# Cross-interaction ranking tower: which tiles take small tables by lookup, and where two banks of picks stand

## The chip, the cores and the metric

One core of one Trainium2 chip. The metric is device time in microseconds of one execution; the median of three runs is given. Everything is float32.

## The reference

For each of 1024 samples, 39 embedding rows of 16 numbers are looked up (`ids`, `tbl_0` to `tbl_38`; 18 tables have 1000 or 1250 rows, the others 12,500 or 125,000). Two layers of cross interactions follow, then three dense layers.

```python
e = jnp.stack([tbl_0[ids[:, 0]], ..., tbl_38[ids[:, 38]]], axis=1)
X0 = inputs; Xi = inputs; res = []
for W in weights:                                   # W0 [39*39, 128], W1 [39*128, 128]
    z = jnp.einsum('bmd,bnd->bdmn', X0, Xi)
    Xi = jnp.einsum('bdp,po->bod', z.reshape(z.shape[0], z.shape[1], M0 * Xi.shape[1]), W)
    res.append(Xi)
z = jnp.sum(jnp.concatenate(res, axis=1), axis=-1)
h = jnp.concatenate([z, dense_ctx], axis=1)
h = jnp.maximum(h @ W_top1 + b_top1, 0.0)
h = jnp.maximum(h @ W_top2 + b_top2, 0.0)
y = h @ W_top3
```

## The kernel before

The batch is cut into 8 tiles of 128 samples, and a tile into 4 chunks of 32 samples. A chunk has 7 steps.

**Rows of a tile.** The row of a big table comes by an indirect DMA of GpSimd, one for each table and tile (line 337), into one of two buffers `rows_sb` (even and odd tiles). A small table can be *looked up* instead. Its rows lie in SBUF in blocks of ten. ScalarE computes how far the sample's id lies from each block's middle (`far`, line 521), VectorE turns that into a 0/1 mask (`small_hot`, line 358), TensorE multiplies mask by table and so picks the block (`pick_blocks`, line 769, three tables to a bank of PSUM), and VectorE selects the row of the block (`small_select`, lines 368 to 384: four instructions, the last but one counts `block_masked`). A tile looks up its first `looked_up(t)` tables and gathers the others: 18 in tile 0, 12 (`HOT`) in tile 1, 6 (`HOT_LATER`) from tile 2 on.

**Turning the rows.** VectorE repeats the rows (`first_repeat`, line 405, for tile 0; `repeat`, line 417, for the others, at step (2, 3), which is chunk 2, step 3, of the tile before), TensorE transposes them (`turn_rows`, line 639, at (2, 3) and (2, 4) of the tile before; for tile 0 ahead of the loop), ScalarE and VectorE copy them to `s_sb`, and SyncE's DMAs make from it the shifted operands `a_sb` and `b_sb` of each chunk (lines 302, 306).

**The loop.** For each chunk and step VectorE multiplies two operands (`product`, line 438, a ring of 7 results `z_sb`), TensorE weighs the product into `acc` (`weigh`, line 658, 8 recorded matmuls, two banks `acc[0]`, `acc[1]` in turn). After the chunk's first weighing TensorE does the pair sums of the chunk before (`pair_sums`, line 687, into the four banks `wide`), which need `x1g_sb` from ScalarE (line 554) and `xd_sb` from VectorE (`diagonals`, line 447, at step 1 of the odd chunks); ScalarE copies them to `g_sb` (line 561). The second layer's sums over `g_sb` (line 703) and the dense layers of the tile before are spread over the steps. In tile 0 the steps hold the context products instead (line 787).

**Where a tile's lookups stand.** TensorE picks tile t+1's banks in tile t at the steps `PICK_AT` into `wide`, VectorE selects at `SELECT_AT`. For tile 1 it is different: its four banks are picked ahead of the loop, after tile 0's transposes, and selected at `FIRST_SELECT_AT`, in chunks 0 and 1. `pair_sums` writes into `wide` and so waits until the selects have read it.

**Order.** Each engine runs its list in order. SyncE's list starts with the ids of samples, tile 0's small ids broadcast to 128 partitions (1152 KB), the constants and the 18 small tables (line 272), then the other ids, the identity, the weights, and last tile 1's small ids (line 289). VectorE's list before the loop: `small_hot(0)`, six selects, cast of the ids (line 482), `first_repeat`, `small_hot(1)`, two copies to `s_sb` (line 488), `fold_weights` (lines 392, 394). The tiles `rest_tables`, `small_ids_sb`, `far_sb`, `early_hot` and `w0_other` share their memory with `b_sb` and `g_sb`, which are written only later.

## Time and profile before

| | |
|---|---|
| median of 3 runs | 448.02 us (446.31 to 450.99) |
| profiled execution | 449.18 us, span 447.4 us |
| granted clock of TensorE, mean | 0.973 |
| TensorE busy | 409.3 us (91%) |
| VectorE busy | 223.8 us (50%) |
| ScalarE busy | 138.6 us (31%) |
| GpSimd busy | 258.0 us (58%), done after about 350 us |
| GpSimd gathers | 246 |

The span runs from the first to the last instruction of the slowest core; the execution's time holds a little more around it. Busy shares are means over stages with different limits. A gather's busy time on GpSimd is its issue; its rows land later.

### The profile page before, as it was taken

What the parts mean: (1) busy time and instruction counts of PE and PEld (TensorE: products, weight loads), DVE (VectorE), ACT (ScalarE), POOL (GpSimd) and SP (SyncE); (2) the same over time, 40 slices, a digit from 0 to 9 for tenths busy, and PEclk for the clock granted to TensorE, in tenths of its full rate; (3) what the DMA queues carried; (4) which work ended last, traced back from release to release, by engine and by line L of the source; (5) the groups of instructions that cost most, each with busy time, mean ns of one, the idle gap of its engine ahead of it and who ended that gap; (6) DMA issues with size and microseconds to landing.
All of it is one profiled execution on the core that took longest, in us unless ns stands there. A gap on an engine that the chain in (4) does not pass through costs nothing.

```text
span 447.4 us, 9880 instructions
## 1 busy us (share of the span) xinstructions
PE 409.3 (91%) x4132; PEld 388.8 (87%) x4132; DVE 223.8 (50%) x373; ACT 138.6 (31%) x254; POOL 258.0 (58%) x250
## 2 busy tenths in 40 slices
PE   0628799899899999999999999999999999999987
PEld 0628587799899999989999999999999999999976
DVE  0754945267555483548445654547354834534111
ACT  3020132542433324232233243333423222322321
POOL 6777777787787777777777777777770000000000
PEclk9956989999999999999999999999999999999989
DMA  5725689978366624664177606762465317440000
GB/s 164 181 66 150 194 231 261 257 229 235 96 194 205 194 72 124 213 194 135 53 217 205 191 8 201 224 183 58 126 208 169 116 59 237 158 152 1 1 1 0
DMA packets 46527, 66.72 MB, mean 149 GB/s; under 512 B 9540, under 2 KB 17712, under 8 KB 46355
## 3 DMA queue, kind: packets, MB, share of 16 engines
q1 hardware_dynamic: 38507, 63.91, 46.1%
q0 software_dynamic: 7872, 2.03, 4.0%
q8 instruction: 32, 0.52, 0.5%
q10 hardware_dynamic: 104, 0.16, 0.2%
q14 instruction: 12, 0.10, 0.1%
HBM read 12.39 MB, written 0.00 MB: 28 GB/s over the span
## 4 chain that ended last, share of the span: by engine, by line
PE 70%; POOL 19%; issue 7%; DMA 2%; DVE 1%; ACT 1%; DVEq 0%
PE acc L658 35%; POOL rows_sb L337 19%; PE top_ps L703 13%; PE wide L687 6%; PE top_ps L725 3%; PE wide L639 2%; PE xg_ps L703 2%; PE wide L769 2%; PE xg_ps L669 2%; PE top_ps L716 1%; PE top_ps L715 1%; DMA rows_sb<-in_tbl,ids_sb 1%; DVE h_sum L455 1%; ACT h_sb L570 1%; PE top_ps L734 1%
## 5 line engine op out<-in xcount | busy, mean ns | idle before, releaser
L337 POOL DMA_INDIRECT rows_sb<-in_tbl,ids_sb x246 | 257.8, 1048 | 76.9 <-issue 74.7
L658 PE MATMUL acc<-w_sb,z_sb 117*128 117x128 f32 (+1 forms) x1792 | 234.3, 279 | 1.0 <-DVE z_sb L438 0.9
L658 PEld LDWEIGHTS acc<-w_sb,z_sb 117*128 117x128 f32 (+1 forms) x1792 | 215.4, 193 | 10.3 <-DVE z_sb L438 4.8
L438 DVE TENSOR_TENSOR z_sb<-b_sb,a_sb 117x512 f32<-117x512 f32 x192 | 129.2, 691 | 105.7 <-PE acc L658 83.5
L561 ACT COPY g_sb<-wide 128x320 f32<-128x320 f32 x124 | 74.4, 752 | 63.5 <-PE wide L687 62.1
L703 PE MATMUL top_ps<-g_sb,w_sb 128*128 128x128 f32 x546 | 72.2, 275 | 0.0
L703 PEld LDWEIGHTS top_ps<-g_sb,w_sb 128*128 128x128 f32 x546 | 66.5, 192 | 0.0
L554 ACT COPY x1g_sb<-acc 128x512 f32<-128x512 f32 x32 | 18.8, 587 | 71.9 <-PE acc L658 71.4
L687 PE MATMUL wide<-xd_sb,x1g_sb 32*128 32x80 f32 x1024 | 36.3, 278 | 3.2 <-issue 1.9
L687 PEld LDWEIGHTS wide<-xd_sb,x1g_sb 32*128 32x128 f32 x1024 | 31.5, 186 | 7.4 <-issue 2.0
L438 DVE TENSOR_TENSOR z_sb<-s_sb,a_sb 78x512 f32<-78x512 f32 x32 | 21.9, 686 | 29.9 <-DMA a_sb<-s_sb 20.0
L639 PE MATMUL wide<-ident_sb,rows_sb 128*124 128x128 f32 x128 | 18.4, 293 | 13.6 <-DVE rows_sb L405 11.6
L639 PEld LDWEIGHTS wide<-ident_sb,rows_sb 128*124 128x124 f32 x128 | 16.7, 190 | 14.8 <-issue 11.8
L547 ACT COPY s_sb<-wide 124x512 f32<-124x512 f32 x30 | 16.1, 591 | 28.1 <-PE wide L639 28.1
L384 DVE TENSOR_REDUCE rows_sb<-block_sb 128x48 f32<-128x480 f32 x22 | 21.2, 965 | 0.8
L769 PE MATMUL wide<-hot_tables,hot_sb 125*128 125x161 f32 (+1 forms) x96 | 17.6, 331 | 0.9 <-DVE s_sb L488 0.9
L725 PE MATMUL top_ps<-h_sb,wt_sb 128*128 128x128 f32 x112 | 15.4, 280 | 2.1 <-ACT h_sb L570 1.8
L769 PE MATMUL wide<-hot_tables,early_hot 125*128 125x161 f32 (+1 forms) x24 | 5.5, 408 | 12.5 <-DVE early_hot L358 12.5
L769 PEld LDWEIGHTS wide<-hot_tables,hot_sb 125*128 125x128 f32 (+1 forms) x96 | 15.8, 216 | 1.2 <-issue 1.2
L725 PEld LDWEIGHTS top_ps<-h_sb,wt_sb 128*128 128x128 f32 x112 | 13.6, 191 | 3.2 <-ACT h_sb L570 2.7
L769 PEld LDWEIGHTS wide<-hot_tables,early_hot 125*128 125x128 f32 (+1 forms) x24 | 5.2, 279 | 12.5 <-DVE early_hot L358 12.5
L417 DVE COPY rows_sb<-rows_sb 128x1248 f32<-128x1248 f32 x7 | 6.2, 885 | 19.4 <-DMA rows_sb<-in_tbl,ids_sb 19.4
(72 smaller groups left out, 197.3 us busy)
## 6 DMA issues: line engine op xcount, KB each, us to landing
b_sb<-s_sb SPq DMA_DIRECT2D x192, 234.0 KB
a_sb<-s_sb SPq DMA_DIRECT2D x94, 78.0 KB
rows_sb<-in_tbl,ids_sb POOLq DMA_INDIRECT x246
hot_ids_sb<-in_hot_ids SPq DMA_DIRECT2D x6, 384.0 KB
small_ids_sb<-in_small_ids SPq DMA_DIRECT2D x1, 1152.0 KB, 6.1
wt_sb<-in_wt SPq DMA_DIRECT2D x2, 512.0 KB
hot_ids_sb<-in_hot_ids SPq DMA_DIRECT2D x1, 768.0 KB
hot_tables<-in_tbl SPq DMA_DIRECT2D x8, 78.1 KB
```

Source lines behind the costliest of these rows:

```text
L337: nc.gpsimd.indirect_dma_start(rows_sb[:, u, f * DIM:(f + 1) * DIM], None, tables[f], bass.IndirectOffsetOnAxis(ap=ids_sb[:, t, f:f + 1], ...
L384: nc.vector.tensor_reduce(rows_sb[:, t % 2, fields.start * DIM:fields.stop * DIM].rearrange("p (f d) -> p f d", d=DIM), block_sb[:, :, :, ...
L438: nc.vector.tensor_tensor(z_sb[0:rows, slot, :], shifted, a_sb[0:rows, q % 2, :], ALU.mult).then_inc(z_ready, 1)
L547: nc.scalar.copy(s_sb[:, t % 2, :, DS * n:DS * (n + 1)], wide[n][0:HEIGHT, :].rearrange("r (d b) -> r b d", d=DS)).then_inc(s_ready, 1)
L554: nc.scalar.copy(x1g_sb[:, c % 2, :, :], acc[c % 2][:, :].rearrange("p (g n) -> p g n", g=GROUPS)).then_inc(x1g_ready, 1)
L561: nc.scalar.copy(kept_samples(c)[:, r], summed(r)).then_inc(g_ready, 1)
L639: last = nc.tensor.transpose(wide[n][0:HEIGHT, k * TILE:(k + 1) * TILE], rows[:, DS * n + k, :], ident_sb[:, :])
L658: last = nc.tensor.matmul(acc[c % 2][:, g * OUT:(g + 1) * OUT], z_sb[0:rows, slot, g * 128:(g + 1) * 128], w0_sb[0:rows, s, :], start=(s = ...
L687: last = nc.tensor.matmul(wide[r][:, g * PAIR * EXT:(g + 1) * PAIR * EXT], x1g_sb[part, c % 2, g, :], xd_sb[part, c % 2, g, :, :].rearrang ...
L703: last = nc.tensor.matmul(bank[:, 0:TILE], w1_sb[:, m, :], g_sb[:, t % 2, m, :], start=(m == 0), stop=(m == FIELDS - 1))
L725: last = nc.tensor.matmul(top_ps[:, k * TILE:(k + 1) * TILE], wt2_sb[:, n, k * 128:(k + 1) * 128], h1_sb[:, n, :], start=(n == 0), stop=(n ...
L769: last = nc.tensor.matmul(bank[:, j * WIDTH:(j + 1) * WIDTH], hot[0:lines[f], f * TILE:(f + 1) * TILE], small_table(f), start=True, stop=True)
```

## The change

The table counts become a list, `LOOKED_UP`: tile 1 looks up all 18 small tables instead of 12 and tile 2 12 instead of 6; the others stay at 6. Gathers of these tables are dropped, six in tile 1 and six in tile 2, so 234 are left.

- Tile 1's small ids are loaded by a second DMA into `small_ids_sb`, right behind the small tables, once ScalarE has read tile 0's. `far(1)` and `small_hot(1)` use tile 0's buffers `far_sb` and `early_hot`; `far(1)` moves ahead on ScalarE, and `small_hot(1)` on VectorE ahead of `first_repeat`, behind a wait for tile 0's picks.
- The first two banks of tile 1 are picked into `acc[0]` and `acc[1]` ahead of tile 0's transposes, and selected after `fold_weights`, ahead of the first product. The first weighing into each waits for that.
- Tile 1's other four banks are picked at (1, 2) to (1, 5) of tile 0, selected at (2, 0), (2, 1) and twice at (2, 2). Tile 2's four banks have the same places in tile 1. The picks ahead of the loop behind the transposes, and the selects in chunks 0 and 1 of tile 0, are gone.
- A gap in memory puts `rest_tables` and `early_hot` under the part of `g_sb` that odd tiles use.

```diff
-HOT, HOT_LATER = 12, 6
+LOOKED_UP = [18, 18, 12, 6, 6, 6, 6, 6]
+PICKED_FIRST = 2
+HOT = max(LOOKED_UP[2:])
...
-PICK_AT = [(1, 2), (1, 3)]
+PICK_AT = [(1, 2), (1, 3), (1, 4), (1, 5)]
 HOT_AT = (0, 3)
-SELECT_AT = [(2, 0), (2, 1)]
-FIRST_SELECT_AT = [(0, 1), (0, 3), (0, 5), (1, 0)]
+SELECT_AT = [(2, 0), (2, 1), (2, 2), (2, 2)]
...
+            early_sbuf("ahead_of_odd_tiles", [128, EARLY_GAP])
+            rest_tables = early_sbuf("rest_tables", [128, small - HOT, WIDTH])
...
+        def picked_first(t):
+
+            return PICKED_FIRST if t == 1 else 0
+
+        def selected_by_chunks(t, k):
+
+            return picked_first(t) + k < looked_up(t) // PER_BANK
...
+            def first_small_ids(t):
+
+                sp.dma_start(small_ids_sb[:, :], small_ids[t:t + 1, :].to_broadcast([128, small * TILE])
+                             ).then_inc(small_ids_in, 16)
...
+            first_small_ids(0)
             sp.dma_start(consts_sb[:, :], consts).then_inc(consts_in, 16)
             for f in range(small):
                 sp.dma_start(small_table(f)[:, 0:BLOCK * DIM], tables[f].rearrange("(p h) d -> p (h d)", h=BLOCK)
                              ).then_inc(small_in[f // PER_BANK], 16)
+            sp.wait_ge(far_ready, 1)
+            first_small_ids(1)
             sp.dma_start(ids_sb[:, 1:, :], by_sample[:, 1:, :]).then_inc(ids_in, 16)
...
-            next_hot_ids(1)
             for t, q in every_chunk:
                 chunk(t, q)
...
-                far, hot = (hot_sb, hot_sb) if t else (far_sb, early_hot)
+                far, hot = (hot_sb, hot_sb) if t > 1 else (far_sb, early_hot)
+                if t == 1:
+                    dve.wait_ge(blocks_picked, banks)
...
-                        select_at = SELECT_AT if t else FIRST_SELECT_AT
-                        if (q, s) in select_at:
-                            k = select_at.index((q, s))
-                            small_select(t + 1, k, wide[k])
+                        for k in range(PARTS):
+                            if (q, s) == SELECT_AT[k] and selected_by_chunks(t + 1, k):
+                                small_select(t + 1, picked_first(t + 1) + k, wide[k])
...
             nc.vector.tensor_copy(small_ids_f[:, 1:, :], ids_sb[:, 1:, 0:small]).then_inc(ids_cast, 1)
+            small_hot(1)
             first_repeat()
-            small_hot(1)
...
             fold_weights()
+            for k in range(PICKED_FIRST):
+                small_select(1, k, acc[k])
             for t, q in every_chunk:
...
+                    act.wait_ge(small_ids_in, 16 * (t + 1))
+                    wait(act, hot_ready, t)
...
+            far(1)
+
             def keep_context(n):
...
-            far(1)
             for n in (0, 2):
                 keep_s(0, n)
...
                 if s == 0:
                     wait(pe, x1g_ready, c - 1)
+                    if c < PICKED_FIRST:
+                        pe.wait_ge(block_masked, banks + c + 1)
...
-                if q == (1 if t else 0) and t + 1 < TILES:
+                if q == 1 and t + 1 < TILES:
                     pe.wait_ge(block_masked, banks_before(t + 2))
...
-                        if (q, s) in PICK_AT and t:
+                        if (q, s) in PICK_AT and selected_by_chunks(t + 1, PICK_AT.index((q, s))):
                             pick_next(t + 1, PICK_AT.index((q, s)))
...
                 pick_blocks(0, k, first_banks[k])
+            pe.wait_ge(hot_ready, 2)
+            for k in range(PICKED_FIRST):
+                pick_blocks(1, k, acc[k])
             pe.wait_ge(ident_in, 16)
             pe.wait_ge(rows_repeated, 3)
             pe.wait_ge(small_rows, banks)
             for n in range(4):
                 turn_rows(0, n)
-            pe.wait_ge(hot_ready, 2)
-            pe.wait_ge(s_ready, 4)
-            for k in range(HOT // PER_BANK):
-                pick_blocks(1, k, wide[k])
             pe.wait_ge(w0_folded, 2)
```

## Rows read from the trace of the kernel before

**Rows 1.** The page's chain that ended last, shares of the span by engine.
```profile
PE 70%; POOL 19%; issue 7%; DMA 2%; DVE 1%; ACT 1%; DVEq 0%
```

**Rows 2.** Timeline of TensorE: start, length in us, line, out<-in, count, [idle before].
```profile
31.25 3.65 PE L639 MATMUL wide<-ident_sb,rows_sb 128*124 128x128 f32 x16 [11.62 <-DVE rows_sb L405]
35.78 5.76 PE L769 MATMUL wide<-hot_tables,hot_sb 125*128 125x161 f32 x24 [0.88 <-DVE s_sb L488]
41.89 1.13 PE L658 MATMUL acc<-w_sb,z_sb 78*128 78x128 f32 x8 [0.35 <-DVE z_sb L438]
...
55.54 1.13 PE L687 MATMUL wide<-xd_sb,x1g_sb 32*128 32x80 f32 x32 [1.88 <-issue]
56.60 4.57 PE L658 MATMUL acc<-w_sb,z_sb 117*128 117x128 f32 x24
...
68.86 2.95 PE L658 MATMUL acc<-w_sb,z_sb 117*128 117x128 f32 x24
...
73.49 1.14 PE L639 MATMUL wide<-ident_sb,rows_sb 128*124 128x128 f32 x8 [0.64 <-DVE rows_sb L419]
...
102.63 0.99 PE L769 MATMUL wide<-hot_tables,hot_sb 125*128 125x161 f32 x6
103.46 1.05 PE L658 MATMUL acc<-w_sb,z_sb 117*128 117x128 f32 x8
...
118.39 1.14 PE L639 MATMUL wide<-ident_sb,rows_sb 128*124 128x128 f32 x8 [1.35 <-DVE rows_sb L419]
```

**Rows 3.** Windows of 1 us, all engines; PEclk is the granted clock of TensorE.
```profile
core 0: us, PE busy (x) PEld busy (x) DVE busy (x) ACT busy (x) POOL busy (x), PEclk, DMA share, GB/s
...
23.00:24.00 1.00, 0.00 (x0) 0.00 (x0) 0.96 (x2) 0.19 (x1) 0.69 (x2) 0.64 0.80 229
...
40.00:41.00 1.00, 1.00 (x8) 1.00 (x8) 0.00 (x0) 0.00 (x0) 0.88 (x1) 0.83 0.77 264
...
58.00:59.00 1.00, 1.00 (x6) 1.00 (x6) 1.00 (x2) 1.00 (x3) 0.71 (x1) 0.50 0.78 260
```

**Rows 4.** Window of TensorE's picks of tile 0 alone: busy (count), granted clock.
```profile
13.00:14.00 1.00, 1.00 (x5) 1.00 0.37 109
```

**Rows 5.** Timeline of VectorE, columns as in rows 2.
```profile
10.89 1.58 DVE L358 TENSOR_SCALAR early_hot<-far_sb 128x2304 f32<-128x2304 f32 x1 [3.07 <-ACT far_sb L521]
14.54 0.16 DVE L368 TENSOR_TENSOR row_sb<-small_ids_f,wide 128x3 f32<-128x3 f32 x1 [2.07 <-PE wide L769]
...
16.53 0.15 DVE L368 TENSOR_TENSOR row_sb<-small_ids_f,wide 128x3 f32<-128x3 f32 x1
...
26.39 0.27 DVE L482 CAST small_ids_f<-ids_sb 128x126 f32<-128x126 int32 x1
...
41.05 0.69 DVE L438 TENSOR_TENSOR z_sb<-s_sb,a_sb 78x512 f32<-78x512 f32 x1 [4.37 <-DMA a_sb<-s_sb]
...
54.65 0.79 DVE L447 TENSOR_TENSOR xd_sb<-xg_ps,consts_sb 128x624 f32<-128x624 f32 x1
...
72.49 0.81 DVE L417 COPY rows_sb<-rows_sb 128x1248 f32<-128x1248 f32 x1 [10.59 <-DMA rows_sb<-in_tbl,ids_sb]
...
117.39 0.81 DVE L417 COPY rows_sb<-rows_sb 128x1248 f32<-128x1248 f32 x1 [7.72 <-DMA rows_sb<-in_tbl,ids_sb]
```

**Rows 6.** The page's load of small ids (last number: us to landing), SyncE's and ScalarE's timelines.
```profile
small_ids_sb<-in_small_ids SPq DMA_DIRECT2D x1, 1152.0 KB, 6.1
...
13.82 0.41 SPq L274 DMA_DIRECT2D ids_sb<-in_ids  x1
...
8.64 2.21 ACT L521 ACTIVATE far_sb<-small_ids_sb,consts_sb 128x2304 f32<-128x2304 int32 x1
...
28.81 1.57 ACT L521 ACTIVATE hot_sb<-hot_ids_sb,consts_sb 128x1536 f32<-128x1536 int32 x1 [5.53 <-DMA hot_ids_sb<-in_hot_ids]
```

**Rows 7.** Timeline of GpSimd: the last gather of tile 1 and of tile 2.
```profile
65.81 0.94 POOL L337 DMA_INDIRECT rows_sb<-in_tbl,ids_sb  x1 [0.30 <-issue]
...
111.45 0.94 POOL L337 DMA_INDIRECT rows_sb<-in_tbl,ids_sb  x1 [0.30 <-issue]
```

**Rows 8.** TensorE alone, loop's start to first pair sums: length, busy (count), clock.
```profile
41.89:55.54 13.65, 11.09 (x76) 1.00 0.66 204
```

27 lines of the change are left out of this document (12 added, 15 removed).

## The prediction, on record before the changed kernel was run

> **What bounds the kernel now.** I read the page's chain first: 70% of it is TensorE, 19% the GpSimd gathers [rows 1]. In order of time the two do not mix: gathers lead up to about 117 us, TensorE from there to the end. So the next view is TensorE's timeline of the first 120 us [rows 2]. It shows three things. The main loop starts at 41.89, just after VectorE's first product, which itself waited 4.37 us for a DMA (41.05) [rows 5]; the 24 picks of tile 1 (35.78, 5.76 us long) lie wholly inside that wait. Inside the loop TensorE is nearly gapless; its waits above half a microsecond that the change can touch are 1.88 at 55.54, 0.64 at 73.49 and 1.35 at 118.39. The last two end with a row copy of VectorE that waited for gathers, 10.59 and 7.72 us [rows 5], yet VectorE's lead of up to seven products absorbed nearly all of that. What is a long wait on VectorE is a short one on the bound engine. Third, the granted clock: half by 24 us, full again during the picks at 40.3, half once more around 58 [rows 3]. After tile 2's turn nothing but TensorE's own work sets the end, so a microsecond added to its loop is a microsecond added to the time.
>
> **What the change does, by its place.** The profiled execution took 449.18 us around a span of 447.4; the median of the three runs is 448.02, 1.16 below. The sum below is made against 449.18 and then carried to the median.
>
> *Gathers.* Six fewer in tile 1 and in tile 2. The 48th gather (last of tile 1) starts at 65.81 and the 81st (last of tile 2) at 111.45 [rows 7], 1.38 us apiece, so tile 1's rows come about 6 x 1.38 = 8.3 us earlier and tile 2's 12 x 1.38 = 16.6 us earlier: about 64 and 101 instead of 72.49 and 117.39. TensorE gets there at about 73 and 117. Both waits go: -0.64 and -1.35. No more can be had, since it is not waiting otherwise.
>
> *Added picks.* A bank of picks in the loop costs 0.83 us, from start to next start (102.63 to 103.46) [rows 2]. Tile 0's chunks now hold four banks (none before): +3.3. Tile 1's hold four instead of two: +1.66. Nothing hides them.
>
> *Picks before the first transposes.* Two banks, 12 matmuls. VectorE makes their mask behind the cast at 26.39 (0.27 us); tile 0's, of the same 2304 columns, took 1.58 [rows 5], so it is ready at about 28.3. The clock is at half there. At that pace a pick takes 0.27 us: twice 0.83/6, and the 24 at 35.78 fit it. So two banks last 3.3 us, to 31.6, against transposes that could start at 31.25: +0.3. But TensorE is then busy without a break through the transposes (3.65 us at half clock) [rows 2], and the clock rose in the trace at 40.3 with picks running since 35.78. The like from 28.3 gives 32.8, and two thirds of the transposes at full clock: 0.67 x 3.65 / 2 = -1.2. The sum of the two lies between +0.3 (no rise) and -0.9; I take -0.5, the two being about equally near.
>
> *The chain to the mask.* SyncE sends tile 1's ids (1152 KB) at about 13.8, behind the table loads; its new wait, for ScalarE's distances, has ended by 10.85 [rows 6]. Queued behind it are the remaining ids, the identity and the weights. The same size landed in 6.1 us at the start; the 768 KB load of before, sent behind the weights, was only read at 28.81 [rows 6]. I take 20 to 24 us, then ScalarE's 2.2 us: ready before VectorE wants it at 26.7. ScalarE's queue holds only set-up behind it. Cost nothing, covered by 0.5 to 4 us of slack; without the cover, 1 us of start for each 1 us late.
>
> *The loop's first microseconds.* The 24 picks at 35.78 cost nothing, but they did one thing: they kept TensorE busy until the loop, and the loop ran at full clock from 41.89 [rows 2, 3]. Now it is idle for about 7 us before the loop (34.4 to 41.4). In the trace idleness from 19.6 gave half clock by 24, so the loop should start at half. If it climbs as it did in the picks (35.78 to 40.3), half the stretch is lost: +2.3. Bounds: 0, and +4.6 if it takes two such stretches. I take 2.3. The page's clock column alone would not say so: it shows 1.00 while TensorE had been idle for 12 us and picks went at about four a microsecond, half of their later pace [rows 4]. The Trainium skill (TensorE: Matmul & The Clock Gate, Part 1) calls the throttled state the default, which activity releases; by that rule the first picks were slow for the clock and the loop's start is too. Going by the column one would put 0 here, and the total comes out 2.3 lower.
>
> *Selects moved off chunks 0 and 1.* A select is 1.99 us of VectorE (14.54 to 16.53) [rows 5]. Four stood among the first eight products, so the diagonals came only at 54.65 and the pair sums at 55.54. In the 13.65 us from 41.89 TensorE was busy for 11.09 [rows 8]: the 2.56 us of waiting go, -2.6. Two selects now stand in VectorE's 4.37 us wait before 41.05: 3.98 us, it just fits. The other four stand behind the first products of chunk 2.
>
> *The dip at 58.* After the waits up to 55.54 the clock was at half, and 24 matmuls took 4.57 us against 2.95 at 68.86 [rows 2, 3]. With no wait there is no dip: -1.6 (bound 0).
>
> *Pair sums now wait for four selects.* From pick 0's end VectorE needs 3 selects, 2 products and the masking part of a fourth: 6.0 + 1.3 + 1.0 = 8.3 us. TensorE has three more banks of picks (2.5) and five weighings (24 matmuls in 2.95, so 8 in 0.98: 4.9) ahead of the pair sums, and in tile 0 two context products of 1.04 (68.86 to 72.85 holds 24 matmuls and one) [rows 2], in tile 1 two groups of eight matmuls of the second layer's sums, about as long. So 9.4 us on either side, a margin of 1.1, and less in tile 1, where VectorE's lead is short: +0.2 (bound 0 to 1.5). Behind that wait stand tile 0's transposes of x and the next weighings, for which VectorE would wait too.
>
> Sum: -0.64 - 1.35 + 3.3 + 1.66 - 0.5 + 2.3 - 2.6 - 1.6 + 0.2 = +0.8. That is 450.0 beside 449.18, and 448.8 beside the median.
>
> **Rivals.**
> *The loop starts at full clock* and the transposes gain: the same sum with 0 for 2.3 and -0.9 for -0.5 gives -1.9, so 446.1. For it: the picks now warm TensorE just before the transposes, and the fall need not come within 7 us. Against: the fall by 24 from 19.6. Chance 0.18.
> *The ids land late and the picks hold the first transposes* (the slower side). From 24.3 us of landing on (26.7 less 2.2 for the distances, and 0.2 for starts) the transposes and the whole loop slip one for one. To be 1% slower it needs +3.7 beyond the sum, a landing at 28; the load of before that was read at 28.81 shows such a time is possible, but that load was last in its queue and this one is ahead of the weights. Price: 449.5 at a landing of 25, 452.5 at 28. Chance 0.12.
> *Selects hold the pair sums.* VectorE falls behind in chunks 1 and 2 of tiles 0 and 1, and gives back 1.5 at each of two places less the 0.2 counted: 451.6. For it: the thin margin in tile 1. Against: VectorE is idle 8 us in chunk 2 of tile 0. Chance 0.12.
> *The gathers' waits stay*, because landing, not issue, is late: +2.0, so 450.8. Against: 8 us of slack. Chance 0.03.
>
> **How the numbers follow.** The forecast has 0.55: neither gain nor loss that can be told, 448.8. A measurement of this kernel tells about 1% from no change, 4.5 us (443.5 to 452.5). Within that lie the forecast, most of the first rival and most of the others; faster takes a third of the first rival (0.06, its time lowered by a rise even earlier and the runs' own spread of 446 to 451) and 0.06 of the forecast's spread; slower takes a third of the second and third rival (0.08) and 0.04 of the rest. So 0.12, 0.76, 0.12. The range reaches from the first rival, less a microsecond for the spread of the runs (445), to the third (452).
>
> **What would show it.** Right: six matmuls of picks in each of four places of chunk 1 at tiles 0 and 1; no wait before the row transposes in chunk 2; pair sums of chunk 0 about 13 us after the loop's start with weighings at twice their length in its first 4 us; gathers of tile 2 done by about 101. Wrong: full clock at the loop's start; transposes later than 31.6; waits over 0.5 us before the pair sums of chunk 1. The prediction fails if the loop's start moves by more than 3 us either way, or if waits that I counted as covered show up on TensorE past tile 1.

## The result and the profile after

The changed kernel takes 452.35 us in the median of 14 runs (450.55 to 460.54); the kernel before, in 14 runs beside it, 448.63 us (446.31 to 450.99). The ratio is 1.009, with a 95% interval of 1.0061 to 1.012: 0.9% slower. Medians and ranges here hold all runs, while ratios and intervals leave out the few slow ones over 1.5% above a kernel's fastest (of the changed kernel one, 460.54). The forecast was 448.8 with a range up to 452.0, so the time lies just above the range. The profiled execution of the changed kernel took 451.92 us, the one of before 449.18.

The page of the changed kernel: span, TensorE's clock in 40 slices (part 2), the chain of work that ended last (part 4), and from part 5 the gathers.

```profile
span 450.1 us, 9950 instructions
...
PEclk9956799899999999999999999999999999999999
...
PE 87%; DVE 4%; ACT 3%; issue 3%; DMA 2%; ACTq 0%; SPq 0%; DVEq 0%
...
L354 POOL DMA_INDIRECT rows_sb<-in_tbl,ids_sb x234 | 238.5, 1019 | 75.4 <-issue 70.7
```

The chain was 70% TensorE and 19% gathers [rows 1]; now GpSimd is gone from it and TensorE has 87%. Twelve fewer gathers did what they were meant to do, and the time did not fall.

TensorE's timeline after (start, length in us, line, out<-in, count, idle before and what ended it), against [rows 2]. Weighings are L682 now, pair sums L711, picks L793, row transposes L661.

```profile
28.27 3.59 PE L793 MATMUL acc<-hot_tables,early_hot 125*128 125x161 f32 x12 [8.70 <-DVE early_hot L377]
32.08 2.49 PE L661 MATMUL wide<-ident_sb,rows_sb 128*124 128x128 f32 x16 [0.22 <-issue]
41.53 2.05 PE L682 MATMUL acc<-w_sb,z_sb 78*128 78x128 f32 x8 [6.96 <-DVE z_sb L457]
...
44.51 5.49 PE L682 MATMUL acc<-w_sb,z_sb 117*128 117x128 f32 x24
...
56.15 1.13 PE L711 MATMUL wide<-xd_sb,x1g_sb 32*128 32x80 f32 x32
...
75.06 1.14 PE L661 MATMUL wide<-ident_sb,rows_sb 128*124 128x128 f32 x8
...
83.04 1.13 PE L711 MATMUL wide<-xd_sb,x1g_sb 32*128 32x80 f32 x32 [1.14 <-ACT x1g_sb L577]
84.11 4.57 PE L682 MATMUL acc<-w_sb,z_sb 117*128 117x128 f32 x24
...
95.39 1.13 PE L711 MATMUL wide<-xd_sb,x1g_sb 32*128 32x80 f32 x32 [0.64 <-ACT x1g_sb L577]
...
122.37 1.04 PE L661 MATMUL wide<-ident_sb,rows_sb 128*124 128x128 f32 x8
```

The waits ahead of the transposes of tile 1 and tile 2 (0.64 and 1.35 in [rows 2]) are gone at 75.06 and 122.37. The pair sums at 56.15 wait for nothing. But the loop starts at half clock behind 6.96 us without work (8 weighings in 2.05, not 1.13; 24 in 5.49, not 2.95), 24 weighings take 4.57 us again at 84.11, and a wait of 0.64 stands at 95.39 that was not there before.

The same stretches as windows of TensorE alone, cut at the pair sums of each chunk: length, busy (count), granted clock, DMA share, GB/s.

```profile
core 0: us, PE busy (x), PEclk, DMA share, GB/s
41.53:56.15 14.62, 14.62 (x76) 0.70 0.68 209
56.15:69.46 13.31, 13.31 (x118) 1.00 0.86 244
69.46:83.04 13.58, 12.44 (x117) 1.00 1.06 282
83.04:95.39 12.35, 11.71 (x93) 0.86 0.67 204
95.39:116.12 20.73, 20.73 (x225) 1.00 0.76 226
116.12:129.57 13.45, 13.45 (x145) 1.00 0.24 62
```

The low clock at the loop's start ends at about 50.3 (windows of 1 us, same columns):

```profile
49.00:50.00 1.00, 1.00 (x6) 0.50 0.76 236
50.00:51.00 1.00, 1.00 (x2) 0.86 0.74 248
```

Set against the same stretches of before (cut at the same pair sums, in us), they give a ledger of where the time went:

| stretch | before | after | difference | forecast |
|---|---|---|---|---|
| up to the loop's start | 41.89 | 41.53 | -0.36 | -0.5 |
| tile 0, chunk 0 | 13.65 | 14.62 | +0.97 | +2.3 - 2.6 |
| chunk 1 (four banks of picks) | 11.63 | 13.31 | +1.68 | +3.3 - 1.6 |
| chunk 2 | 14.30 | 13.58 | -0.72 | -0.64 |
| chunk 3 | 10.08 | 12.35 | +2.27 | 0 |
| tile 1, chunks 0 and 1 | 19.08 | 20.73 | +1.65 | +1.66 |
| chunk 2 | 15.06 | 13.45 | -1.61 | -1.35 |
| to the last pair sums | 300.75 | 301.23 | +0.48 | 0 |
| rest of the span | 20.96 | 19.3 | -1.66 | 0 |

The sum is +2.70 us of span. The last row is no effect of the change: in the profile of before, 78 matmuls of the second layer's sums at 429.34 took 10.57 us at a clock that had fallen, in the profile after 8.95. The same 78 took 10.41 and 10.47 in the profiles of experiments 1 and 3 below, variants of the changed kernel, and 8.95 in that of experiment 4, a variant of the kernel before, so it comes and goes in both. Without it the changed kernel is 4.4 us behind; the medians are 3.7 apart. The rows that need explaining are tile 0's chunks 0 and 3.

ScalarE's timeline after, around the third and fourth pair sums:

```profile
80.44 2.06 ACT L570 COPY s_sb<-wide 124x512 f32<-124x512 f32 x4
82.34 0.65 ACT L577 COPY x1g_sb<-acc 128x512 f32<-128x512 f32 x1
...
93.28 1.58 ACT L542 ACTIVATE hot_sb<-hot_ids_sb,consts_sb 128x1536 f32<-128x1536 int32 x1
94.76 0.57 ACT L577 COPY x1g_sb<-acc 128x512 f32<-128x512 f32 x1
```

Both waits are for the x1g copy, which stands in ScalarE's queue behind something else: at 82.34 behind four copies of s for tile 1, in the kernel before too (1.14 there as well), at 94.76 behind the distances of tile 2, which are twice as wide now that tile 2 looks up twelve tables.

### The profile page after: what moved, and what is told of

It is laid out like the page before. It is cut to its first block, busy times and chain, and to the rows that moved or that the text cites. A ratio compares the mean times of both kernels' runs of the same rounds, so it can differ in the third digit from the quotient of the medians.

```text
span 450.1 us, 9950 instructions
## 1 busy us (share of the span) xinstructions
PE 412.4 (92%) x4156; PEld 392.2 (87%) x4156; DVE 233.7 (52%) x389; ACT 139.9 (31%) x254; POOL 238.7 (53%) x238
## 4 chain that ended last, share of the span: by engine, by line
PE 87%; DVE 4%; ACT 3%; issue 3%; DMA 2%; ACTq 0%; SPq 0%; DVEq 0%
PE acc L682 44%; PE top_ps L727 14%; PE wide L711 8%; PE wide L793 4%; PE wide L661 3%; PE top_ps L749 3%; PE xg_ps L693 2%; PE xg_ps L727 2%; PE top_ps L811 2%; PE top_ps L740 1%; PE top_ps L739 1%; DMA small_ids_sb<-in_small_ids 1%; DVE h_sum L474 1%; DVE block_sb L397 1%; DMA a_sb<-s_sb 1%
## 5 line engine op out<-in xcount | busy, mean ns | idle before, releaser
L354 POOL DMA_INDIRECT rows_sb<-in_tbl,ids_sb x234 | 238.5, 1019 | 75.4 <-issue 70.7
L682 PE MATMUL acc<-w_sb,z_sb 117*128 117x128 f32 (+1 forms) x1792 | 237.8, 282 | 7.0 <-DVE z_sb L457 7.0
L682 PEld LDWEIGHTS acc<-w_sb,z_sb 117*128 117x128 f32 (+1 forms) x1792 | 219.0, 195 | 14.3 <-issue 10.0
L711 PE MATMUL wide<-xd_sb,x1g_sb 32*128 32x80 f32 x1024 | 36.3, 278 | 1.9 <-ACT x1g_sb L577 1.8
L711 PEld LDWEIGHTS wide<-xd_sb,x1g_sb 32*128 32x128 f32 x1024 | 31.4, 186 | 6.1 <-ACT x1g_sb L577 2.6
L403 DVE TENSOR_REDUCE rows_sb<-block_sb 128x48 f32<-128x480 f32 x26 | 25.1, 966 | 0.9
L793 PE MATMUL wide<-hot_tables,early_hot 125*128 125x161 f32 (+1 forms) x36 | 7.4, 369 | 12.6 <-DVE early_hot L377 12.6
L793 PEld LDWEIGHTS wide<-hot_tables,early_hot 125*128 125x128 f32 (+1 forms) x36 | 6.8, 245 | 13.3 <-DVE early_hot L377 12.6
L387 DVE TENSOR_TENSOR row_sb<-small_ids_f,wide 128x3 f32<-128x3 f32 x22 | 3.4, 153 | 27.0 <-PE wide L793 26.9
L661 PE MATMUL wide<-ident_sb,rows_sb 128*124 128x128 f32 x128 | 17.2, 280 | 0.2 <-issue 0.2
L661 PEld LDWEIGHTS wide<-ident_sb,rows_sb 128*124 128x124 f32 x128 | 15.7, 186 | 1.4 <-issue 1.4
L555 ACT COPY ctx_h<-top_ps 128x512 f32<-128x512 f32 x8 | 4.7, 586 | 37.2 <-PE top_ps L811 37.2
L397 DVE TENSOR_TENSOR block_sb<-wide,row_hot_sb 128x480 f32<-128x480 f32 x22 | 14.5, 657 | 0.8
```

Source lines behind the costliest of these rows:

```text
L354: nc.gpsimd.indirect_dma_start(rows_sb[:, u, f * DIM:(f + 1) * DIM], None, tables[f], bass.IndirectOffsetOnAxis(ap=ids_sb[:, t, f:f + 1], ...
L397: nc.vector.tensor_tensor(block_sb[:, :, :, :], blocks[:, :, 0:BLOCK * DIM].rearrange("p f (h d) -> p f h d", h=BLOCK), row_hot_sb[:, :, : ...
L403: nc.vector.tensor_reduce(rows_sb[:, t % 2, fields.start * DIM:fields.stop * DIM].rearrange("p (f d) -> p f d", d=DIM), block_sb[:, :, :, ...
L661: last = nc.tensor.transpose(wide[n][0:HEIGHT, k * TILE:(k + 1) * TILE], rows[:, DS * n + k, :], ident_sb[:, :])
L682: last = nc.tensor.matmul(acc[c % 2][:, g * OUT:(g + 1) * OUT], z_sb[0:rows, slot, g * 128:(g + 1) * 128], w0_sb[0:rows, s, :], start=(s = ...
L711: last = nc.tensor.matmul(wide[r][:, g * PAIR * EXT:(g + 1) * PAIR * EXT], x1g_sb[part, c % 2, g, :], xd_sb[part, c % 2, g, :, :].rearrang ...
```

## The experiments

The theory after this reading: the change loses (a) chunk 0 to low clock, because TensorE has nothing to do between its early picks and the loop, and (b) chunk 3 to a new wait and to a dip of the clock that follows a wait of 1.14 us both kernels have. Rivals: the low clock only fills time that would have been lost to waits anyway; the dips come wherever they come, and removing one wait moves them. Ratios are to runs of the kernel before on the same chip. Pieces of a profile are of one execution, and executions of one kernel differ, so what they show is put beside the median each time.

**1. TensorE kept busy until the loop.** Five banks of picks, whose results nobody reads, between the transposes and the loop.

```diff
             for n in range(4):
                 turn_rows(0, n)
+            for picked, extra in ((None, 2), (banks + 1, 2), (banks + 2, 1)):
+                if picked:
+                    pe.wait_ge(block_masked, picked)
+                for k in range(extra):
+                    for j in range(PER_BANK):
+                        nc.tensor.matmul(top_ps[:, j * WIDTH:(j + 1) * WIDTH],
...
             pe.wait_ge(w0_folded, 2)
```

> The changed kernel, with five extra banks of picks (30 recorded matmuls into a bank that nobody reads) between the first row transposes and the loop, where TensorE was idle for 7 us. Everything else stays. Theory (low clock at the loop's start costs the 4.35 us that 8.7 us at half clock lose): the granted clock stays at full, or is back within 2 us of the loop's start, chunk 0 (start to first pair sums) takes 10.5 to 12 us in place of 14.6, and the time falls by 2.5 to 4.5 us, to 448 to 450. Rival (operands come too slowly for a warm TensorE, so the waits for products take the place of the low clock): clock full, but chunk 0 takes 13 us or more with waits for VectorE's products, and the time falls by less than 1.5 us. Second rival (the extra work delays the loop): start later than 42.5.

Measured: 450.81 us (447.5 to 455.0), ratio 1.006 (1.0027 to 1.0094). TensorE's timeline at the loop's start, and its window up to the first pair sums (columns of windows as above):

```profile
41.54 1.13 PE L682 MATMUL acc<-w_sb,z_sb 78*128 78x128 f32 x8 [1.12 <-DVE z_sb L457]
...
43.22 4.57 PE L682 MATMUL acc<-w_sb,z_sb 117*128 117x128 f32 x24
```
```profile
41.54:53.78 12.24, 12.24 (x76) 0.86 0.70 210
```

The loop starts at full clock and chunk 0 is 2.4 us shorter (14.62 to 12.24), though a dip came soon after the filler's own gaps (1.18 and 1.12 us). So the idle 7 us is the cause of the low clock at the start. The median fell by 1.5 us, less than the profile's gain and less than the 2.5 expected at the least; the intervals of this run and of the changed kernel's overlap, so the gain in time is not shown.

**2. Tile 2's distances ahead of chunk 3's context copies.**

```diff
+                if (t, q) == (0, 3):
+                    far(2)
                 if t == 0:
                     keep_context(2 * q)
...
-                if q == 3 and t + 2 < TILES:
+                if q == 3 and 0 < t and t + 2 < TILES:
                     far(t + 2)
```

> The changed kernel, with ScalarE's distances of tile 2 (1536 wide, 1.58 us) moved ahead of the two context copies of chunk 3 of tile 0. Theory (they hold the copy of chunk 3's sums, for which the pair sums at 95.39 waited 0.64 us): that wait is gone, the time falls by 0.6 us. Rival (the copy waits for something else, or the wait moves on): the wait before the pair sums of chunk 3 stays above 0.4 us and the time does not change.

Measured: 452.04 us (450.0 to 459.19), ratio 1.0082 (1.0053 to 1.0111). The fourth pair sums start without a wait at 95.63, so the placement of those distances made the 0.64. The time cannot be told from the changed kernel's: this profile has its loop's start at 42.87, 1.3 later (taken up in experiment 8), and the same low clock from 84 to 89.

**3. Tile 1's four copies of s ahead of the last context copy of chunk 2.** This takes away the wait of 1.14.

```diff
                     keep_context(2 * q)
+                    if q == 2:
+                        for n in range(4):
+                            keep_s(1, n)
                     keep_context(2 * q + 1)
...
-                if q == 2 and t + 1 < TILES:
+                if q == 2 and 0 < t and t + 1 < TILES:
```

> The changed kernel, with ScalarE's four copies of tile 1's turned rows moved ahead of the second context copy of chunk 2 in tile 0, so that the copy of chunk 2's sums finds ScalarE free. Theory (the wait of 1.14 us at the pair sums of chunk 2 is made by that order, and the low clock from 84.7 to 87.6 follows from that wait): the wait goes to under 0.3 us, there is no low clock between 75 and 95, the time falls by 1.1 us where the dip was not there and 2.7 where it was, 1.1 to 2.7 in the median. Rival (the dip has another cause): the wait goes but the low clock stays, the time falls by 1.1 or less.

Measured: 451.65 us (449.83 to 459.08), ratio 1.0083 (1.0046 to 1.012). TensorE's timeline:

```profile
83.45 1.13 PE L714 MATMUL wide<-xd_sb,x1g_sb 32*128 32x80 f32 x32
84.51 2.94 PE L685 MATMUL acc<-w_sb,z_sb 117*128 117x128 f32 x24
...
94.17 1.13 PE L714 MATMUL wide<-xd_sb,x1g_sb 32*128 32x80 f32 x32 [0.64 <-ACT x1g_sb L577]
...
95.85 8.14 PE L685 MATMUL acc<-w_sb,z_sb 117*128 117x128 f32 x56
```

The wait at 83 is gone and the dip behind it too: 24 weighings in 2.94. The dip then stands behind the next wait, of 0.64 us: 56 weighings take 8.14 us there, against 6.52 in the changed kernel's profile (97.07). The same 1.6 us are lost in this profile, one wait later, and taking away one wait alone brought nothing that can be told. But a wait does not always have a dip behind it. The profiles of experiments 1 and 5 have both waits (1.14 at 80.67 and at 82.66, then 0.65 and 0.64) and full clock behind each; both profiles of the changed kernel, and those of experiments 2 and 6, have the dip behind the 1.14. What decides it stays open.

**4. The kernel before, with TensorE idle before the loop.** Two of three matmuls of each bank of tile 1 are left out.

```diff
             for k in range(HOT // PER_BANK):
-                pick_blocks(1, k, wide[k])
+                nc.tensor.matmul(wide[k][:, 0:WIDTH], hot_sb[0:lines[3 * k], 3 * k * TILE:(3 * k + 1) * TILE],
+                                 small_table(3 * k), start=True, stop=True).then_inc(blocks_picked, 1)
```

> The kernel before, with two of the three matmuls of each of tile 1's four banks of picks ahead of the loop left out (so tile 1's rows of these tables are not the reference's): TensorE has 2.2 us less to do there and is idle before the loop. The loop's start is set by a DMA, so less work alone should change nothing. Theory (those picks kept the clock up for the loop): the loop still starts at 41.9, now at half clock, and the time rises by 1.5 to 4.5 us, to 450 to 453. Rival (the picks were only hidden work): the time is that of before within 1 us.

Measured: 448.6 us (446.07 to 450.92), ratio 1.0013 (0.9978 to 1.0048). TensorE's timeline at the start, and its windows up to the first and second pair sums:

```profile
42.12 2.05 PE L658 MATMUL acc<-w_sb,z_sb 78*128 78x128 f32 x8 [3.58 <-DVE z_sb L438]
```
```profile
42.12:56.45 14.33, 14.33 (x76) 0.72 0.67 206
56.45:66.45 10.00, 10.00 (x93) 1.00 0.83 235
```

The loop starts at half clock, as in the changed kernel, and this costs nothing that can be told. Chunk 0 grows from 13.65 to 14.33 only: at half pace TensorE is busy for all of it, where it was busy for 11.09 and waited for 2.56 before [rows 8]. And without these waits chunk 1 has no dip (10.00 us; 11.63 before). The rival holds: in the kernel before, low clock and waits for selects lie over each other, they do not add up. The profile of experiment 8, whose kernel is that of before up to this point, says the same without leaving out a pick: TensorE was idle for 2.64 us ahead of its loop, half clock lasted from 41.5 to 48.3, and chunk 0 took 13.67, as at full clock (13.65). What chunk 1 gained did not last, though: in the profile here TensorE waited 2.20 us for gathered rows at 74.33, with half clock from there to 77.5, and the seventh pair sums came at 126.51, 0.8 later than before.

**5. Early picks behind the transposes, their mask behind the row copies.**

```diff
+            first_repeat()
             small_hot(1)
-            first_repeat()
...
-            for k in range(PICKED_FIRST):
-                pick_blocks(1, k, acc[k])
             pe.wait_ge(ident_in, 16)
...
                 turn_rows(0, n)
+            for k in range(PICKED_FIRST):
+                pick_blocks(1, k, acc[k])
```

> The changed kernel with one part undone: the two banks of picks stand behind the first row transposes again, and VectorE's mask of tile 1 behind the repeated rows; the other parts stay. In the profiles so far one gather of tile 0 takes 1.7 to 2.0 us in place of 0.94 just when that 2304-wide mask runs, and tile 0's last rows land 0.5 to 1.4 us later. Theory (the mask that moved ahead of tile 0's last gathers slows one of them): the slow gather now lies behind the last gather of tile 0 (28.6), the rows land by 31.2, and TensorE, busy until 38 with the picks, starts the loop at 41.7 to 42.2; the time falls by 0.5 to 2 us. Rival (the slow gather comes from the earlier load of tile 1's ids and the DMA traffic it makes): the slow gather stays at 26 to 28 and the rows land at 31.6 or later.

Measured: 451.85 us (449.49 to 460.69), ratio 1.0073 (1.0037 to 1.0108). The loop starts at 42.27 and chunk 0 lasts 13.50. The picks then end nearer to the loop, the half clock ends at 48.6, and chunk 0 is 1.1 shorter. The start is 0.7 later. The rows were read at 31.64, not by 31.2 as expected and hardly earlier than in the changed kernel (31.74): the gather issued at 27.70 took 1.32 beside VectorE's row copies. In this profile neither wait on ScalarE has a dip behind it:

```profile
82.66 1.13 PE L711 MATMUL wide<-xd_sb,x1g_sb 32*128 32x80 f32 x32 [1.14 <-ACT x1g_sb L577]
83.73 2.94 PE L682 MATMUL acc<-w_sb,z_sb 117*128 117x128 f32 x24
```

So the seventh pair sums come at 127.57, 2.0 ahead of the changed kernel's profile. The profiled execution was among the shortest of its twelve (449.86); the median is not told apart from the changed kernel's.

**6. Fewer looked-up tables: 18, 15, 6.**

```diff
-LOOKED_UP = [18, 18, 12, 6, 6, 6, 6, 6]
+LOOKED_UP = [18, 15, 6, 6, 6, 6, 6, 6]
```

> The changed kernel with 15 tables looked up in tile 1 and 6 in tile 2 (18 and 12 in the change): one bank of picks less in tile 0's loop, two less in tile 1's, three more gathers in tile 1 and six more in tile 2. Theory (each bank of picks costs its 0.83 us of TensorE, the gathers' waits need only the first few of the saved gathers, and the wait of 0.64 us at the pair sums of chunk 3 comes from the 1536-wide distances of tile 2): 3 x 0.83 = 2.5 us less plus 0.6, so 2.5 to 3.1 us below the changed kernel, no wait of TensorE before the transposes of tile 1 (73) and tile 2 (117). Rival (the gathers matter more): waits of over 0.5 us come back there and the time falls by less than 1.5 us.

Measured: 450.33 us (446.48 to 460.53), ratio 1.0017 (0.9981 to 1.0053). No waits for gathers at the transposes of tiles 1 and 2, and none at the fourth pair sums. The dip behind the wait of 1.14 is there (85 to 88). Three of the added banks are gone, about 2.5 us of picks by the bank's 0.83 us, and with them the 0.64 that tile 2's wider distances made; no wait came back in exchange. The gathers of the last three tables of tile 1 and six of tile 2 were not worth that: by the ratios, whose intervals are apart, the time fell by 0.7%.

**7. Together, with filler and without.** Counts of 18, 15, 6, with edits 2, 3 and 5; once with three banks of filler ahead of the loop, once with none.

> Everything that the theory calls a gain, in one: the changed kernel with 15 and 6 tables in tiles 1 and 2, the picks and the mask behind the first transposes, three extra banks of picks into a bank that nobody reads to keep TensorE busy until the loop, tile 2's distances ahead of the context copies of chunk 3, and the copies of tile 1's turned rows ahead of chunk 2's second context copy. Theory by terms, against the changed kernel: picks -2.5, wait at chunk 3 -0.6, wait at chunk 2 -1.1, low clock at the loop's start -1.5 to -3, start -0.5: 6 to 7.5 us less, so 445 to 446.5, below the kernel before by 2 to 3. Rival (the terms overlap or the waits come back elsewhere): no faster than the kernel before.

> The combined kernel (15 and 6 tables, picks and mask behind the first transposes, both reorderings of ScalarE) without the three extra banks of picks that kept TensorE busy until the loop. It tells what the low clock at the loop's start costs by itself. Theory: the loop starts at the same time, at half clock for 7 to 9 us, chunk 0 takes 13.5 to 14.6 us in place of 10.6, and the time is 2.5 to 4 us above the combined kernel, 448.5 to 450. Rival (the clock would be low there in most executions anyway, the profiled one was a lucky one): within 1.5 us of the combined kernel's 446.0.

Measured: 446.04 us (443.13 to 450.87), ratio 0.9941 (0.9906 to 0.9977) with filler, and 446.97 us (446.16 to 447.98), ratio 0.9963 (0.9935 to 0.999) without. Both are faster than the kernel before and than the changed one. With filler, TensorE's timeline at the start, then its windows of chunk 0 and from there to the end of tile 1's chunk 2:

```profile
42.40 1.13 PE L687 MATMUL acc<-w_sb,z_sb 78*128 78x128 f32 x8 [1.06 <-DVE z_sb L457]
```
```profile
42.40:53.02 10.62, 10.62 (x77) 1.00 0.71 213
53.02:121.29 68.27, 67.95 (x675) 1.00 0.82 226
```

Without filler:

```profile
41.93 2.05 PE L687 MATMUL acc<-w_sb,z_sb 78*128 78x128 f32 x8 [5.38 <-DVE z_sb L457]
```
```profile
41.93:55.47 13.54, 13.54 (x77) 0.76 0.73 212
55.47:122.99 67.52, 67.52 (x676) 1.00 0.78 220
```

With both waits on ScalarE gone there is no dip from the first pair sums up to 121 us in either. With the filler chunk 0 is 2.9 us shorter in the profile, yet the medians lie 0.9 apart (on two chips; by the ratios 0.22%, or 1.0 us, with intervals that overlap). That is less than the 2.5 to 4 expected, and the rival of within 1.5 us held: what the filler is worth in time is not shown.

**8. The kernel before with edit 3, and with a mask of tile 1 that nobody needs.** The first asks whether the wait of 1.14 was worth anything before; the second adds one instruction to VectorE's queue ahead of the row copies:

```diff
+            dve.wait_ge(blocks_picked, banks)
+            nc.vector.tensor_scalar(early_hot[:, :], far_sb[:, :], BLOCK / 2, None, ALU.is_lt)
             first_repeat()
```

> The kernel before, with only the copies of tile 1's turned rows moved ahead of chunk 2's second context copy. It has the same wait of 1.14 us at the pair sums of chunk 2 as the changed kernel. Theory: the wait goes, and the time falls by 1.1 us, to 447 (a dip of the clock behind that wait, where there was one, goes as well). Rival (tile 1 is held by its operands' DMAs or gathers anyway): the time lost is only moved to a later wait, within 0.3 us of before.

Measured: 448.31 us (446.34 to 451.42), ratio 0.999 (0.9956 to 1.0024). The wait is gone, but a wait of 1.18 for VectorE's operands stands at 88.99, with low clock from 89 to 100. Nothing is gained: there TensorE, no longer held by the one wait, comes to the next before VectorE is ready, whose product at 88.25 had waited 9.71 us for the DMA of tile 1's operands.

> The kernel before, with one 2304-wide mask of VectorE (the one of tile 0 made once more, same values) put where the change puts tile 1's: behind the cast of the ids, ahead of the repeated rows. Nothing reads it anew. Theory (this mask slows the gather that GpSimd issues at that moment, 0.94 to 1.7 or 2.0 us, and tile 0's last rows land by as much later): a slow gather at 26 to 28, the last copy of rows at 31.6 to 32.2 in place of 30.9 to 31.3, the loop's start 0.7 us later, the time 0.5 to 1 us up. Rival (the slow gather comes from the DMA traffic of the earlier ids): gathers and start as in the kernel before.

Measured: 450.33 us (446.88 to 451.81), ratio 1.0031 (0.9999 to 1.0062). VectorE's timeline, then GpSimd's:

```profile
26.42 1.35 DVE L484 TENSOR_SCALAR early_hot<-far_sb 128x2304 f32<-128x2304 f32 x1
27.83 0.73 DVE L405 COPY rows_sb<-rows_sb 128x1088 f32<-128x1088 f32 x1
28.48 0.22 DVE L408 COPY rows_sb<-rows_sb 128x112 f32<-128x112 f32 x1
32.54 0.24 DVE L405 COPY rows_sb<-rows_sb 128x160 f32<-128x160 f32 x1 [3.84 <-DMA rows_sb<-in_tbl,ids_sb]
```
```profile
26.45 2.23 POOL L337 DMA_INDIRECT rows_sb<-in_tbl,ids_sb  x1 [0.30 <-issue]
```

A gather takes 0.94 us on GpSimd; the one that was issued beside the mask took 2.23 and ended at 28.68, when VectorE's row copies ended (28.70). The last rows are read at 32.54, not 30.91 as before, and the loop starts at 43.11, 1.2 later. So the rival, DMA traffic of the earlier ids, is not needed: this kernel loads its ids where the kernel before does. The mask thus costs nothing on VectorE and holds up the gathers that the transposes wait for. The Trainium skill (SBUF — State Buffer, Who interferes with whom) says that copies and tensor_scalar can take the port pair that VectorE shares with GpSimd for a whole instruction, while GpSimd cannot write descriptors; this trace agrees, with 1.29 us. What the 1.2 us are worth in time is not shown: in this profile TensorE, coming later, waited for no gathered rows at the transposes of tiles 1 and 2, and the seventh pair sums came at 125.03, before those of the kernel before (125.69); the median is 2.0 above that of before, with an interval that touches 1.

In the changed kernel the same stands in VectorE's and GpSimd's timelines:

```profile
26.65 1.57 DVE L377 TENSOR_SCALAR early_hot<-far_sb 128x2304 f32<-128x2304 f32 x1
...
31.74 0.24 DVE L424 COPY rows_sb<-rows_sb 128x160 f32<-128x160 f32 x1 [2.67 <-DMA rows_sb<-in_tbl,ids_sb]
```
```profile
27.34 1.69 POOL L354 DMA_INDIRECT rows_sb<-in_tbl,ids_sb  x1 [0.30 <-issue]
```

The rows land 0.8 later there than in the kernel before, which the transposes made up by running at full clock for most of their 2.49 us. In the profiles of experiments 2, 3 and 6 the delayed gather took 1.94 to 2.00, the rows were read at 31.9 to 32.5, and the loop started at 42.87, 43.47 and 43.63, with the transposes at half clock throughout. Up to the loop's start experiments 2 and 3 leave the changed kernel as it is, so that its own start lies between 41.5 and 43.5, by the execution.

**9. How many tables, with the other edits held fixed.** Without filler, counts of 18, 18, 12 and of 18, 15, 12 (experiment 7 has 18, 15, 6); with filler, 18, 12, 6, and 18, 18, 12 in two runs of one kernel.

> The combined kernel without filler (446.97 us, and steady) with the change's counts, 18 tables in tile 1 and 12 in tile 2. With the filler these counts cost 7 us (453.3 against 446.0) where three banks of picks are worth 2.5. Theory (the other 4 to 5 us there belong to the clock: a filler of matmuls in short bursts, in that kernel followed by 24 us at half clock): without filler the counts cost their 2.5 us, 449.5, and nothing more. Rival (the larger counts cost something else, in waits or in the loop's start): 451.5 or more.

> As e13, with 15 tables in tile 1 and 12 in tile 2: two more banks in tile 1's loop than with 15 and 6, all in a stretch where TensorE has no waits and full clock. Theory: exactly 2 x 0.83 = 1.7 us more, 448.6. Rival (twelve in tile 2 also brings its 1536-wide distances and 768 KB of ids into the way of chunk 3 and of the operands' DMAs): 449.5 or more, and a wait over 0.3 us between 80 and 120.

> The combined kernel with the table counts of the kernel before (12 in tile 1, 6 in tile 2): everything but the lookups. One bank of picks less than with 15, three more gathers in tile 1. Theory (the first saved gathers are the ones that pay: the waits before the transposes of tiles 1 and 2 come back with 0.6 to 3 us in sum, more than before since TensorE arrives earlier): 1 to 3 us above the combined kernel, 447 to 449. Rival (lookups pay nothing at any count): 0.8 us below the combined kernel, 445.2.

> The combined kernel with the table counts of the change (18 in tile 1, 12 in tile 2). Three more banks of picks in the loops of tiles 0 and 1. Theory (a bank costs 0.83 us wherever TensorE is the bound, and the gathers' waits are already gone with 15 and 6): 2.5 us above the combined kernel, 448.5, equal to the kernel before. Rival (fewer gathers and operands on time are worth something too): within 1 us of the combined kernel.

> The same kernel as e10 (combined, with filler, 18 and 12), for a second profile: the first one had TensorE at half clock from 43 to 67 us though it had no wait there. Theory (that stretch is a state of the clock that comes and goes from execution to execution): a profile without it, with a span of 443 to 447, and the same time as e10 within 1.5 us. Rival (something in this kernel holds the clock down each time): the same long stretch.

| counts | filler | median (range), us | ratio to before (95%) |
|---|---|---|---|
| 18, 15, 6 | no | 446.97 (446.16 to 447.98) | 0.9963 (0.9935 to 0.999) |
| 18, 15, 12 | no | 450.24 (449.15 to 455.93) | 1.0062 (1.0035 to 1.0089) |
| 18, 18, 12 | no | 449.15 (448.25 to 454.15) | 1.0029 (0.9998 to 1.006) |
| 18, 12, 6 | yes | 447.38 (445.53 to 450.14) | 0.9976 (0.9945 to 1.0007) |
| 18, 15, 6 | yes | 446.04 (443.13 to 450.87) | 0.9941 (0.9906 to 0.9977) |
| 18, 18, 12 | yes | 453.3 (448.67 to 456.15) | 1.0092 (1.0052 to 1.0131) |
| the same again | yes | 451.51 (447.11 to 453.1) | 1.0055 (1.0017 to 1.0093) |

Three banks more cost 2.2 us without filler (449.15 against 446.97, on two chips; by the ratios 3.0 us), near the 3 x 0.83 = 2.5 expected; from the first to the seventh pair sums the profile has 69.88 us against 67.52. That 18, 15, 12 is slower than 18, 18, 12 fits no theory here; the intervals overlap, and it stays open. With 18, 12, 6 no gather is waited for either, but a wait of 1.79 for operands stands at 88.23 with low clock behind it.

The first profile of 18, 18, 12 with filler showed TensorE busy without a break and at half clock for some 24 us. Windows of TensorE alone:

```profile
50.00:55.00 5.00, 5.00 (x18) 0.50 0.77 232
60.00:65.00 5.00, 5.00 (x47) 0.50 0.86 233
```

The second profile of the same kernel, windows of TensorE alone again:

```profile
42.14:52.75 10.61, 10.61 (x76) 1.00 0.69 214
...
60.00:65.00 5.00, 5.00 (x35) 1.00 0.92 282
89.00:97.00 8.00, 7.97 (x67) 0.57 0.83 242
```

So that long stretch belongs to one execution (456.15 us, the longest of its twelve), not to the kernel. By the medians this kernel is slower with filler than without in both runs, by 2.4 and 4.2 us; the intervals of the ratios overlap. The second profile shows a place where the filler's gain goes. TensorE's timeline:

```profile
89.03 1.36 PE L687 MATMUL acc<-w_sb,z_sb 78*128 78x128 f32 x8 [1.42 <-DVE z_sb L457]
...
93.26 8.13 PE L687 MATMUL acc<-w_sb,z_sb 117*128 117x128 f32 x56
```

VectorE's first product of tile 1 came at 88.29 there, after 9.95 us of waiting for the DMA of its operands, and at 87.96 without filler. Without filler TensorE reached it later and did not wait. With filler chunk 0 was 3.8 us shorter (10.61 against 14.36), yet behind this wait and its half clock the seventh pair sums came at 127.38, against 126.49 without.

**10. The changed kernel once more.**

> The changed kernel itself, a second time and on this chip, for a second profile and more runs. Theory: 1.007 to 1.010 of before; the loop starts at 42.8 to 43.6 with row transposes at half clock (as in three of the four profiles of its variants), or at 41.5 where the clock has risen at 33 (as in its first profile); low clock for 7 to 10 us of chunk 0 in either case. Rival: a start before 42 and full clock.

Measured: 451.38 us (450.27 to 454.46), ratio 1.0081 (1.0053 to 1.0109); the loop starts at 41.55, with low clock in the same two stretches as in the first profile (to about 50, and 84 to 88). The result and its reading repeat. The kernel of 18, 18, 12 without filler (experiment 9) ran on the same chip and differs from this one by edits 2, 3 and 5 alone: 449.15 us, 2.2 less (the intervals of the ratios just overlap, but nine of its twelve runs lie below the lowest here). In the profiles its seventh pair sums come at 126.49 in place of 129.59: chunks 2 and 3 are 1.2 and 2.3 shorter, without a wait or a dip, the start is 0.7 later. So what the waits on ScalarE bring with them is the larger part of what the changed kernel loses to the one before (3.05 us on this chip); the counts themselves, and the half clock at the start, are left in it.

## Why the prediction missed

**Right.** The banks of picks in the loop: +1.65 measured for +1.66 in tile 1, and chunk 1 of tile 0 +1.68 for +3.3 - 1.6. The gather waits: -0.72 and -1.61 for -0.64 and -1.35 in the profiles, and no more was to be had. As a gain in time they were less sure than I took them: with the same gathers TensorE waited 2.20 us in all at these two places in experiment 4, 0.39 in the first profile of experiment 8 and not at all in its second, and with the counts of before and the other edits (18, 12, 6) not at all. The ids of tile 1 were there: ScalarE's distances ran at 22.04, inside the 20 to 24 that I took for their landing and a little before 26.7. The early picks with the transposes: the start moved by -0.36 for -0.5, in part by luck. It did so where the clock rose during the transposes; in the profiles of experiments 2 and 3, the same up to there, it did not rise, and the start was 1.0 and 1.6 us later than before, outside my bounds of +0.3 and -0.9. The loop did start at half clock, so the full-clock rival (446.1) fell. VectorE did not hold the pair sums: no wait for selects in chunk 1 of tile 0 or 1, 0 for my +0.2.

**Missed: "The loop's first microseconds", +2.3, and with it "Selects moved off chunks 0 and 1", -2.6.** Here the size was off. I took 4.6 us at half clock, from the climb during the earlier picks; it lasted 8.7 us, from 41.5 to about 50.3. The climb was read from too late a point: TensorE had been at work since 31.25, with 0.88 us of idleness at 34.9 [rows 2], so the trace showed 9.1 us from the start of work to full clock, not 4.6. Nor is it one number: in the first profile of experiment 8, the same kernel up to there, the clock rose 3.0 us after the first transpose (31.65 to 34.7). What chunk 0 takes with neither low clock nor waits can be read from two profiles of experiments 7 and 9: 10.6 us for the same 76 or 77 matmuls. From there the kernel before lost 13.65 - 10.6 = 3.0 us to its waits (I had 2.6) and the changed kernel loses 14.62 - 10.6 = 4.0 to the clock (I had 2.3, with an upper bound of 4.6). Experiment 4 adds what the sum did not ask: if the kernel before starts its loop at half clock, its chunk 0 takes 14.33 with all four selects in it. At half pace TensorE does not wait for them, so moving them was worth nothing here; they only come on top of each other in a sum, not in the kernel. Experiment 1 prices the low clock at 2.4 us of chunk 0; the 1.5 us of the median beside it are within the intervals.

**Missed: "The dip at 58", -1.6, booked as a gain that lasts.** The dip at 58 did go. It came back at 84, behind the wait of 1.14 us that both kernels have and that no step of mine looked at, since the change left it alone: 24 weighings in 4.57 instead of 2.95. In the kernel before that wait had no dip behind it. Experiment 3 took the wait away, and the dip moved to the next wait. Nor does every execution have it: the profiles of experiments 1 and 5 have the same waits and no dip. Booking the dip's going as a gain that lasts was the error.

**Missed: the wait at 95.39, +0.64, not priced.** My sentence on ScalarE's queue went only as far as the set-up ("ScalarE's queue holds only set-up behind it"). Tile 2's distances are 1536 wide instead of 768, and the copy that the pair sums wait for stands behind them. Experiment 2 shows it: put earlier, they make no wait. Dip and wait together make chunk 3's +2.27 (1.62 and 0.64) for a forecast of 0, the largest part of the miss. With the 1.27 of chunk 0 (+0.97 for -0.3) it is 3.5 us; the forecast's sum was +0.8, and the ledger without its last row is +4.4. Experiment 10 bears the order of size out in time: with these waits gone, at the same counts, the median is 2.2 us lower.

**Missed: "The chain to the mask ... Cost nothing".** The ids cost nothing, the mask did: on VectorE it lay in an idle stretch, but it held up the gather that GpSimd was issuing, and the transposes wait for that row. Experiment 8 prices it at 1.2 us of the loop's start, not of the time. In the profile of the change it was hidden behind transposes at full clock, so it explains little of the miss in that profile; how much of the spread it makes is not shown.

**Open.** The filler's gain is 2.4 to 2.9 us in the profiles and 1 to 1.5 in the medians; the wait for tile 1's operands at 88 to 89 us, which a TensorE that comes earlier runs into, is one place where it went (experiment 9), and low stretches that come and go are a possible other. What makes the clock fall behind one short wait and not behind the next, in one kernel, no run here settled.

## What to carry to other kernels

Removing a wait is worth only what TensorE could do with it at the clock it has there: look at the granted clock of the stretch and at what stands in the next queue before a saved wait is booked. A small wait (here 0.64 and 1.14 us) can cost more through the half clock behind it (1.6) than by itself, though it did not in every execution; and with several such waits in a row, taking one away alone brought nothing that could be told. A wait read from one profile is not a constant of the kernel: look at a second one before it is booked. A trade of gathers for matmuls pays only up to the last gather that somebody waits for: here nine tables fewer than the change took, with the waits in ScalarE's queue gone and the early picks moved back, brought the ratio to the kernel before from 1.009 to 0.9963, and to 0.9941 with filler. That any of the added lookups pays is not shown: 18, 12, 6, the counts of the kernel before, with the other edits and filler, has 0.9976, with an interval that overlaps both.

## What the runs showed of the hardware that I had not expected

At the loop's start the clock stayed at half through 8.7 us of unbroken matmuls, and once through about 24 us. The Trainium skill (TensorE: Matmul & The Clock Gate, Part 1) warns that on trn2 the gate has been seen stuck for more than 50 us, at a quarter of its pulses. No run here shows that: the 24 us of the one profile were at half clock, and the next profile of the same kernel had none of them.

An idle engine's work was not free: 1.35 us of VectorE's mask made a gather of GpSimd 1.29 us longer, and the end of the gather coincided with the end of VectorE's copies behind the mask (28.68 and 28.70). It was so in the changed kernel too (29.03 and 29.07), but not in experiment 2 (28.02 and 28.67).

Runs of the changed kernel lay by their mean granted clock: at 0.977 they took 450.5 to 451 us, at 0.966 to 0.970 451.9 to 454.5, at 0.958 456.5. In other kernels the order is loose: 18, 18, 12 without filler took 448.25 to 451.21 at 0.977.
